# Attention sums and scaling dealt by sequence instead of by head in a two-block transformer kernel

### What is the reference?

```python
x = x + _L0_attn_ref(_layernorm(x), Wq, Wk, Wv, Wo, W_feat)     # the change acts here
x = x + _L0_ffn_ref(_layernorm(x), expert_sel, keys, values)    # 32 experts, 4 chosen per token
x = x + _L1_attn_ref(_layernorm(x), ...)                        # RWKV, 4 layers
x = x + _L1_ffn_ref(_layernorm(x), ...)                         # 16 experts, 8 chosen, and a shared one

# inside _L0_attn_ref: phi(x) = exp(x @ W_feat - |x|^2 / 2) / sqrt(128)
def step(carry, qkv):
    S, z = carry
    q_t, k_t, v_t = qkv
    S = S + jnp.einsum('bhd,bhe->bhde', k_t, v_t)
    z = z + k_t
    num = jnp.einsum('bhd,bhde->bhe', q_t, S)
    den = jnp.einsum('bhd,bhd->bh', q_t, z) + EPS
    return ((S, z), num / den[..., None])
```

### Which lines change?

One bank now holds one sequence with its two heads side by side, instead of one head with its two sequences. The logarithms, the exponential, and VectorE's `excess` and `scale` are cut into pieces of 256 columns, one set for each sequence, and the inverse of sequence 0 starts when sequence 0 is attended. The pieces per pair become 4 logarithms instead of 2, 2 exponentials instead of 1, and 8 VectorE pieces instead of 4. On VectorE all eight pieces stand together at the head of the round, ahead of the odd copy and of mask 0; `correct` goes between masks 1 and 2, and the second odd copy between masks 2 and 3.

```diff
--- before.py
+++ after.py
@@ -60,10 +60,10 @@
 PER_GROUP = [
     (2 * NT, ["v_done"]),
     (NT, ["v_evac", "v_evac2"]),
-    (NP, ["inv_ready", "scaled", "yt_copied", "wo_done"]),
-    (16, ["inv_logged", "proj_done", "stack_odd", "stack_even", "odd_copied", "av_done",
+    (NP, ["yt_copied", "wo_done"]),
+    (16, ["inv_ready", "scaled", "proj_done", "stack_odd", "stack_even", "odd_copied", "av_done",
          "up_done", "h_done", "down_done"]),
-    (32, ["feat_done", "feat_exp", "score_done", "masked"]),
+    (32, ["inv_logged", "feat_done", "feat_exp", "score_done", "masked"]),
     (C1, ["g_done", "silu_done", "su_done", "h1_done", "down1_done"]),
     (C1 - 1, ["u_done"]),
     (3, ["gate_norm"]),
@@ -428,10 +428,10 @@
                 def attend(p, b):
 
                     pe.wait_ge(S["masked"], 32 * g + 4 * p + 2 * b + 2)
-                    pe.wait_ge(S["scaled"], 8 * g + p)
+                    pe.wait_ge(S["scaled"], 16 * g + max(2 * p + b - 1, 0))
                     for h in range(2):
                         sc = scores[:, 2 * b + h, :]
-                        o = bank[AV[h]][:, b * T:(b + 1) * T]
+                        o = bank[AV[b]][:, h * T:(h + 1) * T]
                         v0, v1 = (v_aug[:, 2 * b + i, p, h:h + 2, :].rearrange("p a e -> p (a e)") for i in range(2))
                         pe.matmul(o, v0, sc[:, 0:T], start=True, stop=False)
                         mm = pe.matmul(o[:, P:T], v1, sc[:, T:T + P], start=False, stop=True)
@@ -971,19 +971,18 @@
                     act.activation(feat[:, p % 2, i // 2, i % 2, :], bank[FEAT[i % 2]][:, :],
                                    ACT.Exp).then_inc(S["feat_exp"], 1)
 
-                def log_sums(p):
-
-                    act.wait_ge(S["av_done"], 16 * g + 2 * p + 2)
-                    act.wait_ge(S["scaled"], 8 * g + p)
+                def invert_sums(p, b):
+
+                    act.wait_ge(S["av_done"], 16 * g + 2 * p + b + 1)
+                    act.wait_ge(S["scaled"], 16 * g + max(2 * p + b - 1, 0))
+                    cols = slice(b * T, (b + 1) * T)
                     for h in range(2):
                         rows, dens = slice(64 * h, 64 * h + 64), slice(64 - 64 * h, 128 - 64 * h)
-                        act.activation(rden[rows, :], bank[AV[h]][dens, :], ACT.Ln, bias=den_eps[dens, :],
-                                       scale=math.exp(-DEN_SHIFT)).then_inc(S["inv_logged"], 1)
-
-                def invert_sums(p):
-
-                    act.wait_ge(S["inv_logged"], 16 * g + 2 * p + 2)
-                    act.activation(rden, rden, ACT.Exp, bias=den_shift, scale=-1.0).then_inc(S["inv_ready"], 1)
+                        act.activation(rden[rows, cols], bank[AV[b]][dens, h * T:(h + 1) * T], ACT.Ln,
+                                       bias=den_eps[dens, :], scale=math.exp(-DEN_SHIFT)).then_inc(S["inv_logged"], 1)
+                    act.wait_ge(S["inv_logged"], 32 * g + 4 * p + 2 * b + 2)
+                    act.activation(rden[:, cols], rden[:, cols], ACT.Exp, bias=den_shift,
+                                   scale=-1.0).then_inc(S["inv_ready"], 1)
 
                 j = g - 1
                 for p in range(NP):
@@ -997,16 +996,16 @@
                     if side and p == 1:
                         gate_exp(j, E0)
                     if p >= 1:
-                        log_sums(p - 1)
-                        invert_sums(p - 1)
+                        invert_sums(p - 1, 0)
+                        invert_sums(p - 1, 1)
                     exps(p, 3)
                     if side and p == 0:
                         rstd_group(norm_moe0(j), SIDE0, OUT)
                 if not final:
                     values(g + 1, 1)
                     values(g + 1, 3)
-                log_sums(NP - 1)
-                invert_sums(NP - 1)
+                invert_sums(NP - 1, 0)
+                invert_sums(NP - 1, 1)
                 if not final:
                     values(g + 1, 6)
                     values(g + 1, 7)
@@ -1546,25 +1545,25 @@
                     dve.wait_ge(S["av_done"], 16 * g + (2 * (p - 1) + i // 2 + 1 if p else 0))
                     dve.tensor_tensor(scores[:, i, :], bank[SC][:, 0:3 * P], causal, ALU.mult).then_inc(S["masked"], 1)
 
-                def excess(p, h):
-
-                    rows, dens = slice(64 * h, 64 * h + 64), slice(64 - 64 * h, 128 - 64 * h)
-                    dve.wait_ge(S["inv_ready"], 8 * g + p + 1)
+                def scale(p, b):
+
+                    cols = slice(b * T, (b + 1) * T)
+                    dve.wait_ge(S["inv_ready"], 16 * g + 2 * p + b + 1)
                     dve.wait_ge(S["yt_copied"], 8 * g + p)
-                    dve.scalar_tensor_tensor(out=off[rows, :], in0=bank[AV[h]][dens, :], scalar=DEN_EPS,
-                                             in1=rden[rows, :], op0=ALU.add, op1=ALU.mult)
-
-                def scale(p, h):
-                    rows = slice(64 * h, 64 * h + 64)
+                    for h in range(2):
+                        rows, dens = slice(64 * h, 64 * h + 64), slice(64 - 64 * h, 128 - 64 * h)
+                        dve.scalar_tensor_tensor(out=off[rows, cols], in0=bank[AV[b]][dens, h * T:(h + 1) * T],
+                                                 scalar=DEN_EPS, in1=rden[rows, cols], op0=ALU.add, op1=ALU.mult)
                     dve.wait_ge(S["wo_done"], 8 * g + p)
-                    ins_ = dve.scalar_tensor_tensor(out=yt[rows, :], in0=bank[AV[h]][rows, :], scalar=-1.0,
-                                                    in1=rden[rows, :], op0=ALU.mult, op1=ALU.mult)
-                    if h == 1:
-                        ins_.then_inc(S["scaled"], 1)
+                    for h in range(2):
+                        rows = slice(64 * h, 64 * h + 64)
+                        ins_ = dve.scalar_tensor_tensor(out=yt[rows, cols], in0=bank[AV[b]][rows, h * T:(h + 1) * T],
+                                                        scalar=-1.0, in1=rden[rows, cols], op0=ALU.mult, op1=ALU.mult)
+                    ins_.then_inc(S["scaled"], 1)
 
                 def correct(p):
 
-                    dve.wait_ge(S["scaled"], 8 * g + p + 1)
+                    dve.wait_ge(S["scaled"], 16 * g + 2 * p + 2)
                     dve.scalar_tensor_tensor(out=yt[:, :], in0=off, scalar=-2.0, in1=yt[:, :],
                                              op0=ALU.add, op1=ALU.mult).then_inc(S["yt_copied"], 1)
 
@@ -1573,10 +1572,9 @@
                 for p in range(NP):
                     c, d = p >= 1, p >= 2
                     if d:
-                        excess(p - 2, 0)
+                        scale(p - 2, 0)
+                        scale(p - 2, 1)
                     copy_odd(p, 0)
-                    if d:
-                        excess(p - 2, 1)
                     if side and p == 1:
                         norm_group(norm_moe0(j), SIDE0, group(nrm, j))
                     if c:
@@ -1587,44 +1585,36 @@
                     if c:
                         mask(p - 1, 1)
                     if d:
-                        scale(p - 2, 0)
+                        correct(p - 2)
                     if c:
                         mask(p - 1, 2)
-                    if d:
-                        scale(p - 2, 1)
+                    copy_odd(p, 1)
                     if side and p == 1:
                         copy_logits(j, E0, K0, OUT)
                     if c:
                         mask(p - 1, 3)
                     if side and p == 2:
                         copy_gates(j, E0, OUT)
-                    copy_odd(p, 1)
                     square_odd(p, 1)
-                    if d:
-                        correct(p - 2)
                     if side and p == 1:
                         choose(j, E0, K0)
                         weigh(j, E0)
-                excess(NP - 2, 0)
+                scale(NP - 2, 0)
+                scale(NP - 2, 1)
                 if ahead:
                     values(g + 1, 0)
                 mask(NP - 1, 0)
-                excess(NP - 2, 1)
                 mask(NP - 1, 1)
-                scale(NP - 2, 0)
+                correct(NP - 2)
                 mask(NP - 1, 2)
-                scale(NP - 2, 1)
                 mask(NP - 1, 3)
                 if ahead:
                     values(g + 1, 2)
-                correct(NP - 2)
+                scale(NP - 1, 0)
                 if ahead:
                     values(g + 1, 4)
                     values(g + 1, 5)
-                for h in range(2):
-                    excess(NP - 1, h)
-                for h in range(2):
-                    scale(NP - 1, h)
+                scale(NP - 1, 1)
                 correct(NP - 1)
 
             norm_first(1)
```

### What does the profiler show before the change?

The page is one execution under the profiler, slowest core; times in us unless marked ns, Lnnn a source line. Parts: engine busy times, 40 slices in busy tenths (PEclk is TensorE's granted clock), DMA queues, the critical chain, the costliest instruction groups (busy, mean ns, idle before and its releaser), DMA issues.

```text
span 942.4 us, 10472 instructions
## 1 busy us (share of the span) xinstructions
PE 912.6 (97%) x2798; PEld 465.4 (49%) x2798; DVE 670.0 (71%) x1153; ACT 521.5 (55%) x858; POOL 93.9 (10%) x86
## 2 busy tenths in 40 slices
PE   9999999999999999997999999999999999999998
PEld 3566646665566556664444444343443443334443
DVE  3566657667676667766544486899999999756665
ACT  5555455554655455552110143989898989884222
POOL 0000000000000000000000011123332323401000
PEclk9999999999999999999899999999999999999999
DMA  9200000000000002100354520000000000043333
GB/s 353 114 0 1 1 1 3 1 0 1 0 3 0 0 0 59 35 1 1 98 145 140 155 67 23 0 1 0 1 0 1 0 1 0 1 91 69 75 83 91
DMA packets 17502, 38.15 MB, mean 40 GB/s; under 512 B 2416, under 2 KB 2672, under 8 KB 16944
## 3 DMA queue, kind: packets, MB, share of 16 engines
q1 hardware_dynamic: 17456, 37.61, 14.3%
HBM read 36.16 MB, written 1.44 MB: 40 GB/s over the span
## 4 chain that ended last, share of the span: by engine, by line
PE 83%; ACT 7%; issue 4%; DVE 3%; POOL 0%; ACTq 0%; DVEq 0%; POOLq 0%
PE bank L415 11%; PE bank L423 7%; PE bank L436 6%; PE bank L533 6%; PE bank L521 5%; PE bank L668 5%; PE bank L399 4%; PE bank L616 4%; PE bank L794 3%; PE bank L776 3%; PE bank L657 3%; PE bank L425 3%; PE bank L437 3%; PE bank L782 3%; PE bank L407 3%
## 5 line engine op out<-in xcount | busy, mean ns | idle before, releaser
L415 PE MATMUL bank<-stack,wfeat 128*128 128x512 f32 x256 | 133.0, 604 | 3.6 <-ACT stack L963 3.2
L971 ACT ACTIVATE feat<-bank 128x512 f32<-128x512 f32 x128 | 75.9, 593 | 69.6 <-PE bank L415 67.9
L1547 DVE TENSOR_TENSOR scores<-bank,consts 128x384 f32<-128x384 f32 x128 | 71.4, 557 | 46.4 <-PE bank L425 45.7
L980 ACT ACTIVATE hr<-bank,vec 64x512 f32<-64x512 f32 x64 | 43.6, 682 | 97.8 <-PE bank L437 96.9
L423 PE MATMUL bank<-feat 128*128 128x256 f32 x256 | 83.6, 408 | 5.7 <-DVE scores L1547 2.2
L1554 DVE SCALAR_TENSOR_TENSOR hr<-bank,hr 64x512 f32<-64x512 f32 x64 | 44.1, 689 | 57.7 <-ACT hr L986 56.6
L423 PEld LDWEIGHTS bank<-feat 128*128 128x128 f32 x256 | 40.3, 188 | 84.7 <-issue 69.0
L436 PE MATMUL bank<-scores,v_aug 128*128 128x256 f32 x256 | 77.7, 385 | 0.0
L1651 DVE SCALAR_TENSOR_TENSOR hh<-bank,gb 128x512 f32<-128x512 f32 x64 | 44.0, 689 | 46.4 <-PE bank L521 45.4
L657 PE MATMUL bank<-wk,wrwkv 128*128 128x512 f32 x128 | 61.6, 602 | 5.3 <-ACT feat L1140 5.0
L521 PE MATMUL bank<-nrm,wmoe 128*128 128x512 f32 (+1 forms) x128 | 65.9, 601 | 0.0
(11 more groups left out here) (191 smaller groups left out, 1678.5 us busy)
## 6 DMA issues: line engine op xcount, KB each, us to landing
gb<-gates SPq DMA_DIRECT2D x96, 256.0 KB, 4.1
wrwkv<-in_wrwkv_dram SPq DMA_DIRECT2D x1, 3328.0 KB, 19.2
wgu<-in_wgu_dram SPq DMA_DIRECT2D x1, 1088.0 KB, 20.8
x<-in_x_dram SPq DMA_DIRECT2D x4, 256.0 KB, 4.5
wmoe<-in_keys_dram SPq DMA_DIRECT2D x1, 1024.0 KB, 9.9
wmoe<-in_vals_dram SPq DMA_DIRECT2D x1, 1024.0 KB, 11.7
out_dram<-x SPq DMA_DIRECT2D x4, 256.0 KB, 6.3
wdn<-in_wdn_dram SPq DMA_DIRECT2D x1, 576.0 KB, 21.7
```

What stands on the lines that cost most here:

```text
L415: pe.matmul(bank[FEAT[f % 2]][:, :], wfeat[:, h, :], stack[:, s, h, :], start=True, stop=True).then_inc(S["feat_done"], 1)
L971: act.activation(feat[:, p % 2, i // 2, i % 2, :], bank[FEAT[i % 2]][:, :], ACT.Exp).then_inc(S["feat_exp"], 1)
L1547: dve.tensor_tensor(scores[:, i, :], bank[SC][:, 0:3 * P], causal, ALU.mult).then_inc(S["masked"], 1)
```

### How fast was the old version?

| | |
|---|---|
| time, median of 3 runs | 944.54 us (943.25 to 947.67) |
| the profiled execution's own time | 944.19 us |
| its span | 942.4 us |
| granted TensorE clock, mean | 0.996 |
| PE (TensorE matmul) busy | 912.6 us (97%) |
| DVE (VectorE) busy | 670.0 us (71%) |
| ACT (ScalarE) busy | 521.5 us (55%) |
| chain that ended last | PE 83%, ACT 7%, issue 4%, DVE 3% |
| 30 to 410 us, VectorE's piece of `scale` and `excess` waiting for ScalarE's inverse | 48.6 us in 25 waits |
| 30 to 410 us, VectorE's mask waiting for the score matmul | 41.4 us in 88 waits |

### What was expected?

A loop through three engines, ending in VectorE's mask 0, was taken to pace each head pair. Terms 0.6 + 5.5 + 2.8 + 0.3 - 1.5 = +7.7 us, taken as +6.5: 951.0 us, range 945.5 to 955.5.

### What happened to the run time?

Change in run time: +2.6%.

The changed kernel takes 969.69 us (968.41 to 970.88), against 944.47 us of the kernel before in the same comparison: a ratio of 1.026, 95% interval 1.023 to 1.029, or some 25 us slower. The profiled execution has a span of 969.1 us instead of 942.4.

The account below looks back on a forecast made before the run.

Parts of the forecast that it names:

- What delays mask 0 delays TensorE by as much: Attention's head-pair loop: VectorE's mask 0 is the last link before the next score matmul, so its delay passes fully to TensorE.
- The size of the pieces: VectorE's 64x256 pieces in attention: about 0.42 us each, 0.44 with the gap, estimated from 64x512 and 128x128 pieces.
- ScalarE's first inverse: ScalarE's work for the first sequence of a pair: needs 1.4 us, so VectorE may start at 180.6.
- The steady rounds gain or lose almost nothing: 21 steady attention rounds: mask 0 starts near 184.9 as before; about 0.03 us each, +0.6 us in all.
- The late rounds, +1.85 us each: Round 2 of three groups, VectorE late from routing: mask 0 moves from 148.97 to 150.85, +5.5 us in all.
- copy of logits: VectorE's copy of logits, now behind an odd copy: costs +0.3 us.
- The tails, +0.7 us each: Four tails: mask 0 moves behind all eight pieces and the value copy, about 0.7 us each, +2.8 us in all.
- The last chain, -1.5 us: Last chain: TensorE's 3.21 us wait for yt shrinks by 1.5 us, half of it overlapping the second attend.
- The forecast's strongest way to the other side: If pieces took 0.38 us: mask 0 starts when score 0 allows, 0.25 us earlier in 21 rounds; 942 us.

### Why was the prediction wrong: the direction held, the size did not?

The main cause is VectorE's new order. Eight pieces and a copy now stand ahead of mask 0, on which TensorE's next score matmul depends, and in the middle of them VectorE must wait 0.55 us in every steady round until TensorE has projected out the pair before, since there is one yt buffer. With a second yt buffer and nothing else the changed kernel took 953.0 us instead of 969.7; with nearly the old order of VectorE and the new pieces it took 935.0; with the new order on the kernel before, banks and pieces by head, it took 988.6 in one run. The kernel before took 944.1 beside these three.

A round here runs from mask 0 of one pair of heads to mask 0 of the next. Of these, 17 are steady: each took 11.90 or 11.91 us before. A late round is the one into round 2 of groups 2 to 4, where routing keeps VectorE; a tail is the round into the last pair of each of the four groups. The forecast was 951.0 us, 6.5 more than before, put together from the following steps.

- **"What delays mask 0 delays TensorE by as much": right.** In the changed kernel mask 0 ends at 194.83 and the score matmul starts at 194.97, and rounds grew from 11.90 to 12.50 us as mask 0 moved from 2.87 to 3.46 us behind the round's first projection matmul.
- **The size of the pieces: right.** 64x256 was put at 0.42 us and measured 0.422. "VectorE: DVE Perf Modes" in the Trainium skill, section "The TRN2 errata — SBUF-src ops pay a fixed extra latency per instruction", has (N + 151) / 0.96 ns for a float32 addition of two tensors, which is 424 ns for 256 columns. The pieces are another operation (scalar_tensor_tensor) with one operand in PSUM; at 422 ns this trace agrees with the figure for them too. ScalarE's first inverse took 1.51 us with its gaps where 1.4 was assumed.
- **"The steady rounds gain or lose almost nothing", +0.6 us in 21 rounds (the 17 steady ones and four more): wrong, and the step that failed.** It had VectorE run its eight pieces through from the first inverse on. The pieces that write yt also wait for the projection out of the pair before. In the kernel before they stood between the masks, long after that projection, and never waited for it, so no row showed the wait; moved to the head of the round they met it. The trace of the kernel before had the numbers:

```profile
181.12 1.02 PE L407 MATMUL bank<-yt,wo 128*128 128x512 f32 x2
```

The forecast let the pieces start at 180.6 us, which puts the first yt piece two pieces later at about 181.5, while the projection out ran until 182.1: a wait of some 0.6 us, by this estimate. Measured: a wait of 0.55 us, and rounds longer by 0.59 us in each of the 17 steady ones (10 us); the tails and the rounds behind the late ones had the same wait. The second yt buffer took 0.53 to 0.63 us off each steady round and each tail, after which the steady ones were within 0.06 us of the kernel before.
- **The late rounds, +1.85 us each: right.** 1.72, 1.71 and 1.75 us. The +0.3 us forecast for the copy of logits, which now stands behind an odd copy, can't be seen apart from them: in group 2, mask 3 of the round with the copy came 0.54 us later behind its mask 0, but VectorE's first piece of the next round came 0.29 us sooner behind it than before.
- **The tails, +0.7 us each: too small, by the same wait.** 1.37 to 1.38 us in three groups, 0.76 to 0.84 with two yt buffers; in group 4, which has no value copy, 0.66, and 0.03 with two buffers.
- **The clock: left out.** In the late rounds TensorE stood 1.93, 1.93 and 1.90 us for mask 0; behind two of these three waits the granted clock was 0.50 (1.2 GHz) for 3.4 us, and four masks took 6.35 us instead of 4.90. The clock also fell at the last pair of group 4, behind a wait of 1.89 us (6.65 us instead of 4.90). Together this is 4.6 us in the profiled execution. "TensorE: Matmul & The Clock Gate" in the Trainium skill, section "What's actually happening", says that the gate knows two rates and follows how busy the engine has been recently; the trace shows just these two rates.
- **The last chain, -1.5 us: part of it came.** TensorE's wait for the last yt fell from 3.21 to 1.96 us, and the whole chain from the last mask to the end of attention by 0.9.

So 951 us lies near what the change costs without the wait: the kernel with two yt buffers took 953.0. Even there part of the nearness is luck. Two falls of the clock, in no term of the forecast, cost 2.9 us in it, while the chain at the end shrank by 2.3 us instead of 1.5 and the tails and late rounds came out a little under their terms. The forecast's strongest way to the other side (mask 0 as soon as its score is there) was real too, but it needed the old place of half the pieces and not faster ones; with that it gave 935.0.

### What carries over to other kernels?

Before an instruction is moved forward, list everything it waits for, also the waits that cost nothing where it stands: above all the reader of the buffer that it writes. Compare the time at which that reader ends with the new start, or give the buffer a second copy. On an engine with a fixed order, put ahead of the instruction that feeds the bottleneck only what would otherwise run while the bottleneck is busy anyway. In this kernel a steady round took 11.61 us with half the pieces at its head and 12.50 us with all of them; it was 11.90 before.

### What did the runs show of the hardware that was not expected?

- Waits of TensorE of the same length had different sequels. Of the three waits of 1.90 to 1.93 us in the late rounds, the clock fell behind those in groups 2 and 4 in the changed kernel, and behind those in groups 2 and 3 with two yt buffers. Such a fall to 0.50 lasted 3.4 us and cost 1.44 us or a little more. In the changed kernel, three waits of 1.74 us at the tails of groups 1 to 3 left the clock at 1.0.
- At the end of attention the clock was at 0.50 for 6.8 us in the kernel before, behind a wait of 3.21 us. It was there for 6.8 us in the changed kernel (a wait of 1.96 us), for 3.3 us with two yt buffers (1.95 us), and not at all in the profiled execution with nearly the old order and the new pieces (1.95 us). Of the four executions of that last kernel, two took 933.4 us at a mean granted clock of 1.0 and two 936.5 us at 0.996. Neither the length of the wait nor its place alone decides, then; what does is not shown.
- Halving a ScalarE instruction saves less than halving one of VectorE: the logarithm went from 682 to 470 ns (64x512 to 64x256), the exponential from 722 to 509 ns (128x512 to 128x256), VectorE's pieces from 689 to 422 ns (64x512 to 64x256).
